# Weight sums of 7-product units, input statistics and the load of 127 rows: a change in where they run and when

## The chip, the cores and the metric

One Trainium2 chip, all 8 cores. Every core runs the same program on its own 2 of the 16 sequences; nothing passes between cores. The metric is the device time of one execution in microseconds, that of the slowest core.

## The reference, cut to what matters

```python
x = L0_attn_x                      # (16, 2048, 1024)
# attention part, applied to _layernorm(x)
xz = x @ W_in.T;  u, z = split(xz, 2)          # 2048 + 2048 channels
u = silu(conv1d(u, conv_w, width 3) + conv_b)
A = -exp(A_proj)
delta = softplus(u @ W_dt.T)
delta_A = exp(delta @ A.T);  delta_B_u = (delta @ B_proj.T) * u
xs_t = delta_A_t * xs_(t-1) + delta_B_u_t      # scan over time
ds_t = ds_(t-1) + u_t * xs_t
y = (xs @ C_proj) * z * ds
x = x + _layernorm(y @ W_out.T)
# feed-forward part: one of 8 matrices, chosen by gumbel argmax
x = x + _layernorm(_layernorm(x) @ W[idx] + b[idx])
```

## The kernel before, in words

**Blocks and stages.** A core works through 8 blocks `it` of 256 time steps of both sequences (512 columns). Blocks 0 to 2 are of a plainer form. Blocks 3 to 7 (`ph` 2 to 6, `blocks(ph)` is `ph + 1`) have four stages each:

- *Input stage*: for m in 0..15 `u_unit(it, m)` on TensorE (L769) makes channel tile m of u, ScalarE adds the middle tap (L1839), VectorE the two outer taps (`taps`, L1129 and L1132), ScalarE the silu (L1821). Between them stand the four output products of the block before (`wo_tile`, L655, at m = 1, 5, 10 and at the end; at m = 0 instead of 1 in block 3) with their statistics (`wo_stats`), the residual sum (`h_sum`) and `h_stats` on VectorE. GpSimd makes the sums of inputs (`u_forms`, L2063 to L2070) and the row constants (`norm`, L2012 to L2022, three tiny instructions).
- *Q stage*, units i = 0..7 (delta), *E stage*, units 8..23 (decay and input units, one after the other), *K stage*, units 24..31 (the state's output product) with the 16 `z_unit`s (L922) between them: two z tiles ahead of unit 24, then one ahead of each unit from 26 on. The Q stage also holds the transposes `h_tile` (L684) and products `ff_tile` (L701) of the feed-forward part of the block before.

**A unit** is two channel tiles by two halves of the sum, made with 7 products (x = 1..7) of 8 matmuls each in place of 8 (`product`, L843). TensorE's order is written out by hand: `su_step(i)` is 1(i), 7(i-1), 2(i), 5(i), 4(i-1), 6(i), 3(i-1), where 7(i-1) is product 7 of the unit before; a lead unit (0, 8, 24) has only 1, 2, 5, 6. ScalarE copies the partial sums out of PSUM in the order copy 1 of unit i, copy 3 of i-1, copy 4 of i-1, copy 2 of i (`su_copy`, L1778), VectorE adds the others (`sum_22`, L1359, and `sum_11`, L1367).

**Weights of a unit** are three tiles of `wr`, roles 0, 1, 2, and half of a tile of role 3 that is formed on the chip ("fourth sum": the second half of role 0 minus the second half of role 2). In the E stage the sums that role 2 needs are loaded, and VectorE makes the fourth one (`form_s4`, L1311). In the Q stage VectorE makes both (`forms_q`, L1298 and L1302, unit i ahead of `sum_22(i-1)`); in the K stage GpSimd makes both (`forms_k`, L2080 and L2084), all eight at the end of its program for the block. Product 6 waits for the first, product 3 for the second.

**The ring.** `wr` holds 10 tiles of 512 KB. Tile n is loaded by SyncE (`load_w`, L2286 to L2309) when tile n-10 has been used, strictly in order. From unit 27 on, role 2 of unit i in the K stage (issued at L2305) takes the place of role 1 of unit i-2, whose last reader is product 4 of unit i-2. Product 4(i-2) stands in step i-1.

**Orders around the change.** On ScalarE copy 1 of a K unit i waits, from 26 on, for `y_pair(i-26)`, as both use the same half of `tmp`; copy 3 of unit i-1 is queued behind it, and product 4(i-1) waits for copy 3. On VectorE one turn q of the K stage is: `sum_22(23+q)`, chunks of the next block's inputs (`x_chunk`, L1116 and L1118, two instructions each: 1, 2, 1, 2, 1, 1 chunks in q = 2..7, none in block 7, which has `bias_parts` in q = 2), `sum_11(23+q)`, `y_pair(q-1)` (L1425), `z_mult` twice (L1417). Ahead of it stand `xs_pair` (L1387), `xh_forms(6)`, `z_mult(0)`, `z_mult(1)`, `xh_forms(7)` (L1345, L1349, L1352; product 5 of unit 24 waits for it), `d_pair(6)` (L1403, L1406), `t_pair(7)` (L1393), `d_pair(7)`.

**Input rows.** The next block's rows are loaded in four parts of 128 rows (`load_x`, L2224) into the two halves of `x1`; `x_stats` (L1078, L1079, L1081) takes their statistics, GpSimd their constants (`norm(1, ...)`). SyncE issues the loads in the E stage, in front of weight tiles E12, E35 and E42 of 56 (the first two parts at E11, after a wait for the last delta), VectorE takes the statistics in the E stage at p = 2, 3, 5, 6. As the rows are shifted by one, the second half of each sequence has only 127 rows for block 7 (`r = min(128, L - lo)`). In the Q stage `x1` holds sums of the delta units.

At the start of the Q stage `product` 6 of unit 0 waits for `forms_q(0)`, which VectorE does after the last `h_sum`; `h_tile(it-1, 0)` stands right behind product 6 on TensorE and waits for all four `h_sum` of that block. `h_sum(3)` waits for `norm(2, c + 3)` on GpSimd. On ScalarE `ff_norm(it-1, 3)` stands behind copy 2 of unit 8.

## Time and profile before

| | us |
|---|---|
| three runs, median | 2686.53 |
| three runs, lowest and highest | 2686.23, 2729.94 |
| the profiled execution, its own time | 2684.25 |
| its span, slowest core (core 3) | 2682.7 |
| spans of the 8 cores | 2665.5 to 2682.7 |
| granted TensorE clock, mean of a core | 0.979 to 0.982 |

The profile is of core 3. Times in the rows count from the start of its span. The input stages of blocks 3 to 7 begin near 953, 1285, 1613, 1941 and 2306 us, the E stages near 1073, 1405, 1733, 2061 and 2430, the last output stage at 2630. "PEclk" 1.00 is 2.4 GHz and 0.50 is 1.2 GHz.

### The profile page before, as it was taken

What the parts mean: (1) busy time and instruction counts of PE and PEld (TensorE: products, weight loads), DVE (VectorE), ACT (ScalarE), POOL (GpSimd) and SP (SyncE); (2) the same over time, 40 slices, a digit from 0 to 9 for tenths busy, and PEclk for the clock granted to TensorE, in tenths of its full rate; (3) what the DMA queues carried; (4) which work ended last, traced back from release to release, by engine and by line L of the source; (5) the groups of instructions that cost most, each with busy time, mean ns of one, the idle gap of its engine ahead of it and who ended that gap; (6) DMA issues with size and microseconds to landing.
All of it is one profiled execution on the core that took longest, in us unless ns stands there. A gap on an engine that the chain in (4) does not pass through costs nothing.

```text
span 2682.7 us, 50886 instructions; the slowest of 8 cores (2665.5 to 2682.7 us)
## 1 busy us (share of the span) xinstructions
PE 2505.8 (93%) x17008; PEld 1656.9 (62%) x17008; DVE 1677.4 (63%) x2523; ACT 837.5 (31%) x1398; POOL 588.2 (22%) x916
## 2 busy tenths in 40 slices
PE   7999999999999999889999899998999779899988
PEld 5544444446444467766677666786667656577864
DVE  6307774336467565796667966678665566666965
ACT  6542210005221035331453213532145221344312
POOL 2101222111113031123401234012340014320042
PEclk9999999999999999999999999999999889999999
DMA  9967899992667644986348763587625667337851
GB/s 211 218 153 182 244 234 206 214 215 54 201 202 171 216 148 133 262 232 210 121 153 265 204 231 101 183 268 200 237 74 191 197 193 208 133 121 218 260 169 44
DMA packets 180689, 501.47 MB, mean 187 GB/s; under 512 B 20820, under 2 KB 20820, under 8 KB 178388
## 3 DMA queue, kind: packets, MB, share of 16 engines
q1 hardware_dynamic: 167620, 457.83, 55.3%
q0 software_dynamic: 12816, 40.38, 10.4%
q8 instruction: 145, 2.38, 0.4%
q14 instruction: 108, 0.88, 0.2%
HBM read 458.27 MB, written 79.71 MB: 201 GB/s over the span
## 4 chain that ended last, share of the span: by engine, by line
PE 73%; DVE 11%; issue 7%; DMA 6%; ACT 2%; SPq 1%; POOL 0%; DVEq 0%; ACTq 0%; POOLq 0%
PE ps L843 25%; PE ps L655 8%; PE ps L922 6%; PE ps L863 6%; PE ps L888 6%; PE ps L877 6%; PE ps L901 6%; PE ps L769 5%; DMA wr<-s_w 4%; PE ps L701 3%; DVE tmp L1129 1%; DVE h L1375 1%; DVE hnT L1349 1%; DVE sm L1078 1%; DMA x<-xt 1%
## 5 line engine op out<-in xcount | busy, mean ns | idle before, releaser
L843 PE MATMUL ps<-act,wr 128*128 128x256 bf16 x5760 | 700.9, 276 | 75.4 <-DMA wr<-s_w 40.2
L843 PEld LDWEIGHTS ps<-act,wr 128*128 128x128 bf16 x5760 | 566.0, 99 | 173.9 <-issue 89.1
L843 PE MATMUL ps<-tmp,wr 128*128 128x256 bf16 x1920 | 240.4, 275 | 14.0 <-ACT h L1778 14.0
L769 PE MATMUL ps<-xnT,wr 128*128 128x258 bf16 x2000 | 233.8, 274 | 13.9 <-DVE tmp L1132 10.9
L922 PE MATMUL ps<-xnT,wr 128*128 128x512 bf16 x1024 | 236.3, 385 | 2.0 <-DMA wr<-s_w 2.0
L2012 POOL TENSOR_SCALAR sm<-sm 128x1 f32<-128x1 f32 x129 | 34.1, 265 | 881.2 <-DVE sm L1081 879.0
L769 PEld LDWEIGHTS ps<-xnT,wr 128*128 128x128 bf16 x2000 | 193.7, 98 | 53.0 <-issue 20.0
L655 PE MATMUL ps<-wo_sb,act 128*128 128x512 bf16 x1024 | 225.9, 379 | 0.0
L1778 ACT ACTIVATE h<-ps 128x256 f32<-128x256 f32 x300 | 112.1, 383 | 333.4 <-PE ps L843 290.4
L843 PEld LDWEIGHTS ps<-tmp,wr 128*128 128x128 bf16 x1920 | 188.5, 99 | 40.2 <-issue 16.5
L922 PEld LDWEIGHTS ps<-xnT,wr 128*128 128x128 bf16 x1024 | 100.3, 98 | 122.2 <-issue 8.3
L1778 ACT ACTIVATE tmp<-ps 128x256 f32<-128x256 f32 x160 | 60.9, 384 | 363.5 <-PE ps L843 310.8
L655 PEld LDWEIGHTS ps<-wo_sb,act 128*128 128x128 bf16 x1024 | 100.1, 98 | 115.9
L1839 ACT ACTIVATE tmp<-ps,cbsb,cwsb 128x512 f32<-128x512 f32 (+1 forms) x128 | 98.0, 766 | 228.7 <-PE ps L769 227.7
L863 PE MATMUL ps<-act,wr 128*128 128x512 bf16 x768 | 167.5, 379 | 0.0
L1437 DVE TENSOR_TENSOR tmp<-ps,act 128x512 f32<-128x512 f32 x48 | 33.2, 692 | 180.4 <-PE ps L888 180.4
L2080 POOL TENSOR_TENSOR wr<-wr 128x1024 bf16<-128x1024 bf16 x40 | 93.2, 2330 | 179.8 <-DMA wr<-s_w 179.6
L863 PEld LDWEIGHTS ps<-act,wr 128*128 128x128 bf16 x768 | 75.0, 98 | 90.0 <-issue 0.5
L1129 DVE SCALAR_TENSOR_TENSOR tmp<-ps,cwsb,tmp 128x512 f32<-128x512 f32 (+1 forms) x128 | 94.3, 737 | 38.7 <-ACT tmp L1839 38.5
L843 PE MATMUL ps<-ffs,wr 128*128 128x256 bf16 x640 | 101.5, 284 | 17.8 <-ACT tmp L1778 17.8
L877 PE MATMUL ps<-wo_sb,wr 128*128 128x512 bf16 x512 | 115.7, 379 | 0.0
L888 PE MATMUL ps<-wo_sb,wr 128*128 128x512 bf16 x512 | 115.7, 379 | 0.0
(202 smaller groups left out, 3698.5 us busy)
## 6 DMA issues: line engine op xcount, KB each, us to landing
wr<-s_w SPq DMA_DIRECT2D x480, 512.0 KB, 6.5
s_w<-wr SPq DMA_DIRECT2D x120, 512.0 KB, 11.5
wr<-s_w SPq DMA_DIRECT2D x240, 256.0 KB, 6.3
wr<-wst POOLq DMA_DIRECT2D x64, 512.0 KB, 15.5
h<-x SPq DMA_DIRECT2D x32, 512.0 KB, 8.4
o<-h SPq DMA_DIRECT2D x31, 512.0 KB, 8.0
h<-wst SPq DMA_DIRECT2D x11, 1024.0 KB, 11.9
x<-x SPq DMA_DIRECT2D x22, 512.0 KB, 8.4
```

The costliest lines, as they stand in the source:

```text
L655: i = e.matmul(bank(b + hf), mt(yy[it], k, g * 128, (g + 1) * 128), wo_sb[:, k * DM + hf * 512:k * DM + hf * 512 + 512], start=(k == 0), s ...
L769: i = e.matmul(bank(b + s)[:, 0:W], wt(n, (m % 2) * 8 + k), xt[:, k, s, :], start=(k == 0), stop=(k == 7))
L843: c = e.matmul(dst, w[:, k * 128:(k + 1) * 128], src[:, at:at + T], start=(k == 0 and x in (1, 2, 5)), stop=(k == 7), skip_group_check=True)
L863: i = e.matmul(bank(dt_bank(it, m)), wt(n, in_half(k)), mt(ud[it], k), start=(k == 0), stop=(k == 15))
L877: i = e.matmul(bank(A_BANK[j % 3]), wt(n, in_half(k)), mt(dl[it], k), start=(k == 0), stop=(k == 15))
L888: i = e.matmul(bank(B_BANK[j % 3]), wt(n, in_half(k)), mt(dl[it], k), start=(k == 0), stop=(k == 15))
L901: i = e.matmul(bank(A_BANK[c_ring(it, m)]), wt(n, in_half(k)), mt(xh[it], k), start=(k == 0), stop=(k == 15))
L922: i = e.matmul(bank(z_bank(it, m)), wt(n, (m % 2) * 8 + k), xt[:, k, :, 1:1 + T], start=(k == 0), stop=(k == 7))
L1129: e.scalar_tensor_tensor(acc, u2[:, :, 0:T], cwsb[:, 3 * m:3 * m + 1], acc, op0=ALU.mult, op1=ALU.add).then_inc(v_conv, 1)
L1778: e.activation(su_sum(i)[:, o:o + T], bank(2 * su_set(i))[:, 0:T], AF.Identity).then_inc(a_s[n], 1)
L1839: e.activation(seqs(slot(xs, u_ring(it, m), NW))[:, s0:2, :], u2[:, s0:2, 1:1 + T], AF.Identity, bias=cbsb[:, m:m + 1], scale=cwsb[:, 3 * ...
L2080: e.tensor_tensor(c[:, HT:2048], c[:, 0:HT], a[:, 0:HT], op=ALU.subtract).then_inc(g_fk, 1)
```

## The change

GpSimd's `forms_k` goes; one VectorE function `forms_su` takes its place and that of `forms_q`. Unit 0's two sums move from behind the last `h_sum` to m = 13 of the input stage. Units 24 and 25 are formed behind `xh_forms(7)` and `d_pair(6)`, units 26 to 31 in turns q = 1..6, behind `sum_22` and ahead of the chunks, `sum_11` and `y_pair`. The loads of the next block's rows move from the E stage to the input stage (behind weight tiles Q1, Q4, Q5), their statistics to m = 5 (two), m = 10 and the end of that stage; GpSimd computes all four constants behind `u_forms(7)` and ahead of `norm(2, c + 3)`. ScalarE's copies into `x1` wait for the last statistics. A load of 127 rows is issued as one of 15 and one of 112. `ff_norm(it-1, 3)` stands one unit later, `o_sum(it-1, 3)` one p later.

```diff
-            if i < 8:
-                e.wait_ge(v_fq, 2 * (8 * (it - 3) + i) + 2)
-            elif i < 24:
+            if 8 <= i < 24:
                 e.wait_ge(v_fe, 16 * (it - 3) + i - 8 + 1)
             else:
-                e.wait_ge(g_fk, 2 * (8 * (it - 3) + i - 24) + 2)
+                e.wait_ge(v_fq if i < 8 else v_fk, 2 * (8 * (it - 3) + i % 8) + 2)
...
                 if x == 6 and not 8 <= i < 24:
-                    e.wait_ge(v_fq if i < 8 else g_fk, 2 * (8 * (it - 3) + i % 8) + 1)
+                    e.wait_ge(v_fq if i < 8 else v_fk, 2 * (8 * (it - 3) + i % 8) + 1)
                 if x == 3:
...
                 else:
-                    e.wait_ge(x_in[t % 2], 16 * (2 * (it - 2) + t // 2 + 1))
+                    e.wait_ge(x_in[t % 2], 16 * (2 * (it - 2) + t // 2 + 1)
+                              + 16 * (t // 2 + 1) * (it == NIT - 1) * (t % 2))
                     a = slot(x1, t % 2, DM)
...
-            def forms_q(it, p):
-
-                q = 2 * (8 * (it - 3) + p)
-                na, nc_, nt = (N[(it - 1,) + su_tile(p, r)] for r in (0, 2, 3))
+                    e.tensor_tensor(y, d[:, 0:HT], a[:, 0:HT],
+                                    op=ALU.subtract).then_inc(done, 1)
+
+            def forms_su(it, i, done):
+
+                q, p = 2 * (8 * (it - 3) + i % 8), i % 8
+                na, nc_, nt = (N[(it - 1,) + su_tile(i, r)] for r in (0, 2, 3))
                 a, c = wslot(na), wslot(nc_)
...
                 e.tensor_tensor(c[:, HT:2048], c[:, 0:HT], a[:, 0:HT],
-                                op=ALU.subtract).then_inc(v_fq, 1)
+                                op=ALU.subtract).then_inc(done, 1)
                 wait_free(e, nt)
-                e.wait_ge(v_fq, q + 1)
+                e.wait_ge(done, q + 1)
                 e.tensor_tensor(wslot(nt)[:, p % 2 * HT:(p % 2 + 1) * HT], a[:, HT:2048],
-                                c[:, HT:2048], op=ALU.subtract).then_inc(v_fq, 1)
+                                c[:, HT:2048], op=ALU.subtract).then_inc(done, 1)
...
                     for m in range(16):
+                        if m in (5, 10) and it + 1 < NIT:
+                            x_stats(it + 1, m // 5 * 2 - 2)
+                            if m == 5:
+                                x_stats(it + 1, 1)
+                        if m == 13:
+                            forms_su(it, 0, v_fq)
                         if m in (int(it > 3), 5, 10):
...
                         taps(it, m)
+                    if it + 1 < NIT:
+                        x_stats(it + 1, 3)
                     wo_stats(it - 1, 3)
                     h_sum(it - 1, 3)
-                    forms_q(it, 0)
                     for i in range(1, 9):
                         if i < 8:
-                            forms_q(it, i)
+                            forms_su(it, i, v_fq)
                         if i in (2, 4, 6):
...
                         form_s4(it, 9 + 2 * p)
+                        if p == 1:
+                            o_sum(it - 1, 3)
                         if p > 0:
...
                             form_s4(it, 10 + 2 * p)
-                        if p == 0:
-                            o_sum(it - 1, 3)
                         if p > 1:
...
                             d_pair(it, p - 1)
-                        if ph < NPH - 1 and p in XSTAT_P:
-                            x_stats(it + 1, XSTAT_P.index(p))
                         sum_11(it, 9 + 2 * p)
...
                     xh_forms(it, 7)
+                    forms_su(it, 24, v_fk)
                     d_pair(it, 6)
+                    forms_su(it, 25, v_fk)
                     t_pair(it, 7)
...
                             sum_22(it, 23 + q)
+                        if 0 < q < 7:
+                            forms_su(it, 25 + q, v_fk)
                         if it + 1 < NIT:
...
                         e.wait_ge(v_xa, xapp(it + 1))
+                        if it + 1 < NIT:
+                            e.wait_ge(v_s[1], 3 * x_ord(it + 1, 3) + 3)
                     elif i < 8:
...
                         su_copy(it, i, 2)
-                        if i == 8:
+                        if i == 9:
                             ff_norm(it - 1, 3)
...
-
-            def forms_k(it, p):
-
-                q = 2 * (8 * (it - 3) + p)
-                na, nc_, nt = (N[(it - 1,) + su_tile(24 + p, r)] for r in (0, 2, 3))
-                a, c = wslot(na), wslot(nc_)
-                wait_weights(e, na)
-                wait_weights(e, nc_)
-                e.tensor_tensor(c[:, HT:2048], c[:, 0:HT], a[:, 0:HT],
-                                op=ALU.subtract).then_inc(g_fk, 1)
-                wait_free(e, nt)
-                e.wait_ge(g_fk, q + 1)
-                e.tensor_tensor(wslot(nt)[:, p % 2 * HT:(p % 2 + 1) * HT], a[:, HT:2048],
-                                c[:, HT:2048], op=ALU.subtract).then_inc(g_fk, 1)
...
                     u_forms(it, 7)
+                    if it + 1 < NIT:
+                        for t in range(4):
+                            norm(1, x_ord(it + 1, t))
                     norm(2, c + 3)
...
                         decay_firsts(it, p)
-                        if it + 1 < NIT and p in XSTAT_P:
-                            norm(1, x_ord(it + 1, XSTAT_P.index(p)))
                         keep_lasts(it, p)
-                    for p in range(8):
-                        forms_k(it, p)
                     continue
...
                     e.wait_ge(v_xa, xapp(it))
+                if r < 128:
+                    e.dma_start(slot(x1, t % 2, DM)[112:r, :],
+                                xin[s, lo + 112:lo + r, :]).then_inc(x_in[t % 2], 16)
+                    r = 112
                 e.dma_start(slot(x1, t % 2, DM)[0:r, :],
...
                         continue
-                    if (tag, j) == ("E", 11):
-                        e.wait_ge(a_ln, 8 * (it - 3) + 8)
+                    if (tag, j) == ("Q", 1):
                         load_x(it + 1, 0)
                         load_x(it + 1, 1)
-                    if (tag, j) in (("E", 34), ("E", 41)):
-                        load_x(it + 1, 2 + (j - 34) // 7)
+                    if (tag, j) in (("Q", 4), ("Q", 5)):
+                        load_x(it + 1, j - 2)
                     if (tag, j) == ("K", 5):
```

## Rows read from the trace of the kernel before

**Rows 1.** Waits of TensorE: us in total, times, longest.

```profile
PE ps L843 <- DMA wr<-s_w: 40.2, 11, 16.1
PE ps L843 <- DVE hnT L1352: 29.0, 8, 6.4
PE ps L843 <- ACT tmp L1778: 17.8, 10, 3.9
...
PE ps L843 <- ACT h L1778: 14.0, 10, 2.5
PE ps L843 <- DVE h L1359: 13.0, 15, 1.3
...
PE ps L843 <- DVE tmp L1359: 6.0, 8, 2.0
```

**Rows 2.** E stages of blocks 5 and 6: us, busy by engine, clock, DMA, GB/s.

```profile
1733.00:1858.00 125.00, 116.20 (x984) 95.74 (x983) 103.51 (x150) 46.00 (x89) 21.88 (x43) 0.99 0.89 259
2061.00:2222.00 161.00, 121.15 (x983) 98.81 (x983) 102.63 (x147) 45.96 (x89) 21.38 (x43) 0.88 0.66 199
```

**Rows 3.** DMA rate in block 6's E stage, 40 slices of 4.0 us.

```profile
GB/s 382 333 178 243 199 101 26 246 167 176 239 25 199 79 161 267 358 164 201 334 318 246 365 98 26 249 175 235 165 25 20 232 317 240 223 312 297 78 96 167
```

**Rows 4.** Start of block 4's E stage on TensorE (start, us; idle before, releaser).

```profile
1420.78 1.91 PE L843 MATMUL ps<-tmp,wr 128*128 128x256 bf16 x16 [2.09 <-ACT h L1778]
```

**Rows 5.** VectorE, first of the three instructions of a row statistic.

```profile
1508.18 0.67 DVE L1078 BATCH_NORM_STATS2 sm<-x 128x6 f32<-128x512 f32 x1
```

**Rows 6.** VectorE line 1352: ns min/median/max.

```profile
L1352 DVE TENSOR_TENSOR hn<-act,hn x10: 292/292/294, 1176.5 to 2539.8; 128x256 bf16<-128x256 bf16 x10
L1352 DVE TENSOR_TENSOR hnT<-act,hnT x10: 292/2152/2232, 1197.4 to 2554.7; 128x256 bf16<-128x256 bf16 x10
```

**Rows 7.** TensorE at block 4's unit 24.

```profile
1536.23 0.37 PE L843 MATMUL ps<-hnT,wr 128*128 128x256 bf16 x1 [6.42 <-DVE hnT L1352]
```

**Rows 8.** The stretch behind that wait, columns as in rows 2.

```profile
1536.00:1542.00 6.00, 5.77 (x29) 4.13 (x30) 5.69 (x6) 0.93 (x3) 0.00 (x0) 0.53 0.00 0
```

**Rows 9.** VectorE, the scan in `d_pair`: busy us, mean ns, idle before.

```profile
L1406 DVE TENSOR_TENSOR_SCAN act<-ones,h 128x1024 bf16<-128x1024 bf16 x35 | 80.2, 2292 | 3.6
```

**Rows 10.** SyncE issues role 2 of unit 27, block 3.

```profile
1224.61 0.33 SPq L2305 DMA_DIRECT2D wr<-s_w  x1
```

**Rows 11.** GpSimd begins unit 27's sums, block 3.

```profile
1229.41 2.12 POOL L2080 TENSOR_TENSOR wr<-wr 128x1024 bf16<-128x1024 bf16 x1 [12.71 <-DMA wr<-s_w]
```

**Rows 12.** VectorE, one weight sum of 128x1024.

```profile
L1311 DVE TENSOR_TENSOR wr<-wr x80: 680/683/694, 1084.5 to 2533.9; 128x1024 bf16<-128x1024 bf16 x80
```

**Rows 13.** VectorE, first instruction of a chunk.

```profile
L1116 DVE TENSOR_TENSOR x<-x,xn x40: 680/693/2623, 879.0 to 2296.2; 128x512 f32<-128x512 f32 x40
```

**Rows 14.** VectorE, `y_pair`, block 3.

```profile
1227.59 1.23 DVE L1425 TENSOR_TENSOR act<-h,tmp 128x1024 bf16<-128x1024 f32 x1 [0.24 <-DVE tmp L1367]
```

**Rows 15.** ScalarE, one copy out of PSUM (page, part 5).

```profile
L1778 ACT ACTIVATE tmp<-ps 128x256 f32<-128x256 f32 x160 | 60.9, 384 | 363.5 <-PE ps L843 310.8
```

**Rows 16.** Chain of waits, two steps of block 3's K stage: start, us.

```profile
1220.10 6.11 PE ps L843 x56
...
1229.71 6.11 PE ps L843 x56
```

**Rows 17.** SyncE issues role 2 of unit 28, block 7.

```profile
2585.99 0.32 SPq L2305 DMA_DIRECT2D wr<-s_w  x1
```

**Rows 18.** GpSimd begins unit 28's sums, block 7.

```profile
2589.49 2.49 POOL L2080 TENSOR_TENSOR wr<-wr 128x1024 bf16<-128x1024 bf16 x1 [6.58 <-DMA wr<-s_w]
```

**Rows 19.** `bias_parts`, block 7: us, VectorE busy, clock, DMA, GB/s.

```profile
2572.90:2581.00 8.10, 7.53 (x12) 1.00 0.62 204
```

**Rows 20.** TensorE at block 4's unit 0.

```profile
1346.98 1.80 PE L843 MATMUL ps<-act,wr 128*128 128x256 bf16 x8 [2.53 <-DVE wr L1298]
```

**Rows 21.** GpSimd, `norm(2, c + 3)` of block 4, first and third.

```profile
1343.71 0.23 POOL L2012 TENSOR_SCALAR sm<-sm 128x1 f32<-128x1 f32 x1 [2.51 <-DVE sm L1081]
...
1344.83 0.26 POOL L2022 TENSOR_SCALAR sm<-sm 128x1 f32<-128x1 f32 x1 [0.18 <-POOL sm L2015]
```

More of the change, by code:

```diff
@@ L37 @@
 XSTAT = (6, 8, 10, 12)
-XSTAT_P = (2, 3, 5, 6)
 def blocks(ph):
@@ L419, in build_program @@
         v_fq = sem("v_fq")
+        v_fk = sem("v_fk")
         v_fe = sem("v_fe")
-        g_fk = sem("g_fk")
         g_fx = sem("g_fx")
@@ L1285, in forms @@
                     o = HT * (src == "B")
+                    y = wslot(N[ph, "Y", p])[:, o:o + HT]
                     wait_free(e, N[ph, "Y", p])
                     e.wait_ge(done, 3 * p + 1)
-                    e.tensor_tensor(wslot(N[ph, "Y", p])[:, o:o + HT], d[:, 0:HT],
-                                    a[:, 0:HT], op=ALU.subtract).then_inc(done, 1)
-            def forms_q(it, p):
-                q = 2 * (8 * (it - 3) + p)
-                na, nc_, nt = (N[(it - 1,) + su_tile(p, r)] for r in (0, 2, 3))
+                    e.tensor_tensor(y, d[:, 0:HT], a[:, 0:HT],
[3 more added lines that the diff above has]
+                na, nc_, nt = (N[(it - 1,) + su_tile(i, r)] for r in (0, 2, 3))
                 a, c = wslot(na), wslot(nc_)
```

## The prediction, made before the changed kernel was run

> **What bounds the kernel now.** First the waits of TensorE over the whole span [rows 1]: here it idles on this core, and these six lines are 120 us. Then the stage windows [rows 2]: TensorE is busy for 116.2 of the 125 us of an E stage, so work that is not on it costs nothing by itself, and each place has to be read for the wait that ends last there. Then the timelines around each wait. The five late blocks repeat the same four places: the start of the Q stage (2.5 us, on VectorE), the start of the E stage (2.1), the end of the E stage (3), and the K stage (some 10). Block 6 stands out: its E stage takes 161 us where block 5's takes 125 [rows 2]. The sum below is made against the profiled execution's 2684.25 us; the median of the runs shown is 2.3 us above it.
>
> **E stage: the load of 127 rows, the statistics, `ff_norm`.** The 40 slices of DMA rate in block 6 hold two places, each of some five slices, with a slice or two near 25 GB/s [rows 3]. 127 x 4 KB are 520 KB; at 25 GB/s that is 21 us, and in the waits the weight tiles queued around it are what TensorE waits for: most of the 40.2 us is this, longest 16.1 [rows 1]. Only block 7's rows have 127, so only block 6 pays. The Trainium skill (DMA: Bandwidth & Descriptors, section on why a DMA increments its semaphore by 16) says that the number of engines of such a load is the largest one up to 16 that divides its rows: 127 would be on one engine, 112 on 16, 15 on 15. By that rule the two new parts cost what other loads do; the 25 GB/s agree with one engine. Without that rule: even if the 15 rows (61 KB) went at 25 GB/s they would take 2.5 us, in the input stage, where the wanted weights are far ahead. I take block 6 down to block 5's time: -36, which has the low clock behind both stalls in it (0.88 against 0.99) [rows 2].
> The statistics are four times two instructions of 0.67 and a small one, 1.6 us each [rows 5], in blocks 3 to 6. The waits on L1359 writing `h` are 13.0 us in 15 [rows 1], all in those blocks: with 6.3 us less on VectorE they go, at worst half: -12. Two megabytes of row loads also leave this stage, whose DMA share is 0.89; of the short waits for weights I take off 2.
> At the start of the E stage TensorE waits for product 4(8) [rows 4]: the copy that it needs is behind `ff_norm(3)`, which waits for GpSimd. One unit later that answer is there. Of the 14.0 us of this releaser [rows 1] five waits are this one: -11, and -2 for the clock. Sum of the E stages: -36 -12 -2 -11 -2 = **-63**. `o_sum(3)` one p later is wanted by nobody before p = 2: 0.
>
> **Start of the K stage.** Line 1352 takes 292 ns in the middle of the E stage and 2152 here, beside GpSimd's sums of 2.12 us [rows 6, 11]. `xh_forms(6)` and `(7)` hold four such instructions, 7.5 us more, and the wait for them is 29.0 us in all [rows 1], 6.42 in block 4 [rows 7]; behind it TensorE runs at 1.2 GHz (granted clock 0.53 over 6 us) [rows 8], which costs 3 us a block. The Trainium skill (SBUF — State Buffer, Who interferes with whom) calls this an exclusive lock: of a VectorE instruction with two SBUF inputs and a GpSimd one that reads SBUF, the later blocks until the other ends; the rows agree, 2.16 being 0.29 and most of 2.12. With no sums on GpSimd all this goes: with L1359's 5 us there, -29 -5 -15 = -49. What is late next: behind `xh_forms(7)` VectorE now has sums 24 and 25 (four of 0.68 [rows 12]), two `d_pair` (2.3 each [rows 9] and 0.5 of small work), `t_pair` of about `y_pair`'s 1.2, a small copy and two `z_mult` of about 0.7: 10.9 us, 2.8 of it new, before `sum_22(24)`. `xh_forms(7)` can end 1.9 us before product 5(24) is through, and product 3(24) comes 6 products of 0.87 us (6.11 / 7 [rows 16]) later: 1.9 + 5.2 = 7.1 of cover for 11.3. I take a wait of 3.9 at product 3(24) in each block, and 1.5 for the clock: +27. Sum **-22**. Bounds: the wait 2 to 6 us, so -31 to -11.
>
> **K stage, units 27 to 31: the new wait on VectorE.** GpSimd waits for the weights beside everything; it waited 12.7 us for unit 27's [rows 11]. VectorE now waits for the same tiles in order, and queued behind are the chunks, `sum_11` and `y_pair`. That closes a loop: product 4(i-2) ends and frees the tile, SyncE loads role 2 of unit i, VectorE forms, does chunks, `sum_11`, `y_pair(i-26)`; that lets ScalarE make copy 1 of unit i and behind it copy 3 of i-1; that releases product 4(i-1). Its length: product 0.87; its end to SyncE's issue 0.1 (1220.10 + 5 x 0.87 = 1224.47 [rows 16], 1224.61 [rows 10]); issue to form 4.8 (1224.61 to 1229.41 [rows 10, 11]); two sums 1.4 [rows 12]; n chunks of two instructions of 0.69, 1.4n [rows 13]; `sum_11`, also 0.69 long, 0.6; `y_pair` 0.2 + 1.2 [rows 14]; two copies of 0.38 and their starts 0.9 [rows 15]. That is some 10.2 + 1.4n. TensorE's own step is 9.6 us (1220.10 to 1229.71 [rows 16]). So each step waits 0.6 + 1.4n: n = 1, 2, 1, 2, 1 gives 12.8 us a block. Where fewer loads run, in block 7, issue to form is 3.5 us [rows 17, 18], and longer steps thin the loads; I take 11. The waits of 3 to 4 us that a late chunk causes now (most of 17.8 [rows 1], 3.3 a block) are swallowed, and so are the chunks' blocked instructions (0.69 becomes up to 2.6 [rows 13]). Net +7.7 in blocks 3 to 6: +31. Block 7 has no chunks, and its loop of 8.9 hides; in its turn 2 `bias_parts` (8.1 us, 6.3 with no GpSimd beside it [rows 19]) now starts behind unit 27's sums: +3. Clock behind waits over 2.5 us: +4. Sum **+38**; bounds: 0, if the tiles come 2 us earlier, and +124, if they come 2 us later and the clock falls at each wait.
>
> **Start of the Q stage.** The wait of 2.53 for `forms_q(0)`, once a block [rows 20], goes as unit 0's sums are made at m = 13; their weights are loaded by then. But `h_tile(0)`, right behind product 6(0), waits for `h_sum(3)`. In block 4 it could start at 1346.98 - 2.53 + 0.87 = 1345.3 [rows 20], and `h_sum(3)` ends a weight sum (0.69 and 0.1) before 1346.98, at 1346.2. GpSimd's `norm(2, c + 3)` began 2.51 us after its last input sum; from first to third instruction it takes 1.4 us [rows 21]. Four such norms now stand ahead: 5.5 less 2.5, 3.0 us later at least. The two sums at m = 13 push the last three taps, hence silu 15 and `u_forms(7)`, by 1.4 us, up to 3 if they meet GpSimd's input sums: 1.5 of it counts. So `h_sum(3)` ends at 1350.7 and `h_tile(0)` waits 5.4, with a few tenths for starts 5.7. Against 2.5 that is +3.2 in blocks 3 to 6 and +1.5 for the clock: +19; block 7 has no such norms: -2. Sum **+17**, bounds 0 and +30. The three statistics at m = 5 and 10 stand while VectorE waits for `wo_tile`, the fourth while it waits for `wo_tile(3)`: 0; without that cover 6.3 us a block. The four row loads on SyncE wait for nothing that is not done, except parts 2 and 3, for statistics of m = 5; the weight tiles behind them are wanted a stage later: 0. Copies into `x1` wait for statistics finished before: 0.
>
> **Sum.** -63 -22 +38 +17 = -30: 2684.25 - 30 = 2654, and on the median's level **2657 us**, own range 2636 to 2686 (chance 0.62).
>
> **Rivals.**
> (1) *The loop does not bite* (0.2). For it: TensorE's wait for these weights is nil now, and DMA has a share near 0.6 in the K stage. Against: SyncE issues role 2 exactly when product 4 has ended. Without the +38: 2657 - 38 = 2619.
> (2) *Slower: the loop decides.* Place: product 4 of units 26 to 30. Price: with 2 us more from issue to form (6.8) a step waits 2.6 + 1.4n, 23 a block; 4 x 12 more than the 11 taken, 12 more in block 7, and a fall of the clock at nearly all of the 20 waits, 1.5 each, some 26 more than counted: 2657 + 86 = 2743. From about 6 us on, one more than the row, the change loses: 1 us costs 4 x 7 and block 7's share. Against: loads get rarer when TensorE waits. 0.12.
> (3) *The 127 rows still hurt*, as two loads on few engines: the +36 come back, 2693. Against: it is moved where the ring is ahead. 0.03.
> The remaining 0.03 are mixtures.
>
> **Chances.** What a measurement tells from no change is 2%, 54 us: faster means under 2633. That is most of rival 1 and a tail of the forecast: 0.19. Slower means over 2740: half of rival 2 and a little more, 0.07. Within: 0.74. The range takes in the forecast, rival 3 and the nearer halves of rivals 1 and 2: 2612 to 2706.
>
> **What would show it.** Right: block 6's E stage at about 120 us and no slices near 25 GB/s; L1352 at 0.29 everywhere; TensorE waiting at L684 for `h_sum` (L1149 before) at 5 us in four blocks, at product 3(24) for L1359 at 4, and for ScalarE's copies into `tmp` five times a K stage at 1 to 4 us, while VectorE's first sum of units 27 to 31 waits 5 us for weights. Wrong: no VectorE wait for `wr` in the K stage (rival 1), or waits of 4 us and more at each product 4 with clock falls (rival 2).

## The result, and the profile after

| | before | after |
|---|---|---|
| median of 4 runs each, us | 2686.38 | 2646.72 |
| lowest, us | 2683.91 | 2641.23 |
| span of the slowest core in the profiled execution, us | 2682.7 | 2639.6 |

The ratio is 0.985, with a 95% interval of [0.983, 0.9869]: 40 us less, under the 2% that counts as a difference here, and 10 us below the forecast of 2657. Now and then an execution of any of these programs is disturbed and takes up to 15% longer; the ratios leave such runs out, medians don't, so below the ratios are compared. Core 3, whose rows stand ahead of the prediction, has the same span after (2639.6) as the slowest core, and the rows here are of core 3. Most line numbers are some lines off the ones before (L843 is now L840, L1359 is L1358, L1778 is L1788).

Waits of TensorE after the change: us in total, times, longest (compare [rows 1]).

```profile
PE ps L840 <- ACT tmp L1788: 34.6, 20, 4.9
PE ps L681 <- DVE h L1147: 28.1, 6, 6.9
PE ps L840 <- DVE tmp L1358: 22.6, 10, 4.2
...
PE ps L840 <- DMA wr<-s_w: 6.7, 7, 1.6
PE ps L840 <- ACT h L1788: 3.9, 6, 0.8
```

Four of the six old groups are gone or mostly gone: the weights (40.2 to 6.7), `hnT` (29.0, no row any more), `h` from VectorE (13.0, none), and ScalarE's `h` fell from 14.0 to 3.9. Three took their place: ScalarE's copies into `tmp` doubled, `sum_22` at the start of the K stage went from 6.0 to 22.6, and the wait for `h_sum` at L681 is new.

The E stages of blocks 5 and 6 (cut between the same points of the work as [rows 2]; same columns) and the DMA rate in the second, 40 slices of 2.9 us (compare [rows 3]):

```profile
1734.50:1853.30 118.80, 115.94 (x1008) 97.77 (x1007) 97.93 (x143) 46.74 (x91) 7.33 (x28) 1.00 0.83 250
2065.00:2182.00 117.00, 114.73 (x997) 96.93 (x998) 96.42 (x142) 46.49 (x90) 7.57 (x28) 1.00 0.83 252
```

```profile
GB/s 378 335 345 15 167 293 263 112 190 349 244 265 289 342 328 210 221 391 249 239 173 294 349 265 69 264 392 207 185 295 389 265 104 253 409 63 286 333 115 155
```

Block 6 takes what block 5 takes, 117 us for 161. One slice is still at 15 GB/s, but in this window TensorE waits for weights once, for 1.1 us. So a low slice alone is no sign of a slow load; several of them, with TensorE waiting for weights behind, were.

VectorE's line 1351 with output `hnT` (ns min/median/max; compare [rows 6]):

```profile
L1351 DVE TENSOR_TENSOR hnT<-act,hnT x10: 291/292/293, 1194.1 to 2503.1; 128x256 bf16<-128x256 bf16 x10
```

Start of block 4's Q stage, TensorE at `h_tile(0)`:

```profile
1351.85 1.01 PE L681 MATMUL ps<-ident,hn 128*128 128x128 bf16 x8 [6.88 <-DVE h L1147]
```

GpSimd ahead of it:

```profile
1342.22 0.67 POOL L2080 TENSOR_TENSOR act<-act 128x256 bf16<-128x256 bf16 x1
1342.98 0.23 POOL L2022 TENSOR_SCALAR sm<-sm 128x1 f32<-128x1 f32 x1
...
1349.95 0.26 POOL L2032 TENSOR_SCALAR sm<-sm 128x1 f32<-128x1 f32 x1 [0.18 <-POOL sm L2025]
```

Five norms of three instructions, one every 1.46 us from 1342.98 to 1350.21: the next block's four first, the one that TensorE waits for last.

The K stage of block 4. First TensorE at product 3(24) and, as two of the waits for a copy, at products 4(27) and 4(30):

```profile
1537.51 1.86 PE L840 MATMUL ps<-act,wr 128*128 128x256 bf16 x8 [4.25 <-DVE tmp L1358]
...
1568.61 0.60 PE L840 MATMUL ps<-ffs,wr 128*128 128x256 bf16 x4 [2.23 <-ACT tmp L1788]
...
1602.30 0.60 PE L840 MATMUL ps<-ffs,wr 128*128 128x256 bf16 x4 [2.27 <-ACT tmp L1788]
```

Then SyncE's issues of role 2 for units 28 and 31, whose sums these two products wait for by way of the loop, and VectorE's first sums of the same units:

```profile
1557.71 0.32 SPq L2304 DMA_DIRECT2D wr<-s_w  x1
...
1591.37 0.32 SPq L2304 DMA_DIRECT2D wr<-s_w  x1
```

```profile
1561.00 0.69 DVE L1297 TENSOR_TENSOR wr<-wr 128x1024 bf16<-128x1024 bf16 x1 [3.57 <-DMA wr<-s_w]
...
1596.45 0.69 DVE L1297 TENSOR_TENSOR wr<-wr 128x1024 bf16<-128x1024 bf16 x1 [5.37 <-DMA wr<-s_w]
```

and VectorE's waits for those tiles over the whole span:

```profile
DVE wr L1297 <- DMA wr<-s_w: 109.0, 25, 6.5
```

This is the loop that the prediction describes: VectorE stops 25 times, 4.4 us each, with the chunks, `sum_11` and `y_pair` queued behind. From issue to sum it is 3.3 and 5.1 us in these two, 3.5 on average over the 25 of this core (the prediction's pair of rows had 4.8).

### The profile page after: what moved, and what is told of

It is laid out like the page before. It is cut to its first block, busy times and chain, and to the rows that moved or that the text cites. A ratio compares the mean times of both kernels' runs of the same rounds, so it can differ in the third digit from the quotient of the medians.

```text
span 2639.6 us, 50896 instructions; the slowest of 8 cores (2629.4 to 2639.6 us)
## 1 busy us (share of the span) xinstructions
PE 2497.7 (95%) x17008; PEld 1653.8 (63%) x17008; DVE 1659.2 (63%) x2603; ACT 838.0 (32%) x1398; POOL 392.6 (15%) x836
## 4 chain that ended last, share of the span: by engine, by line
PE 79%; DVE 8%; issue 5%; DMA 5%; ACT 2%; POOL 1%; SPq 0%; DVEq 0%; ACTq 0%; POOLq 0%
PE ps L840 31%; PE ps L652 7%; PE ps L919 6%; PE ps L860 6%; PE ps L885 6%; PE ps L874 6%; PE ps L898 6%; PE ps L766 5%; DMA wr<-s_w 4%; PE ps L698 4%; DVE tmp L1127 1%; DVE act L1424 1%; DVE tmp L1130 1%; DVE wr L1297 1%; ACT tmp L1849 1%
## 5 line engine op out<-in xcount | busy, mean ns | idle before, releaser
L840 PE MATMUL ps<-act,wr 128*128 128x256 bf16 x5760 | 698.1, 276 | 38.0 <-DVE tmp L1358 22.4
L840 PEld LDWEIGHTS ps<-act,wr 128*128 128x128 bf16 x5760 | 566.7, 99 | 130.8 <-issue 46.6
L840 PE MATMUL ps<-tmp,wr 128*128 128x256 bf16 x1920 | 237.7, 273 | 3.1 <-ACT h L1788 3.1
L1788 ACT ACTIVATE h<-ps 128x256 f32<-128x256 f32 x300 | 115.2, 385 | 290.9 <-PE ps L840 286.6
L840 PEld LDWEIGHTS ps<-tmp,wr 128*128 128x128 bf16 x1920 | 187.5, 98 | 27.6 <-issue 4.4
L1788 ACT ACTIVATE tmp<-ps 128x256 f32<-128x256 f32 x160 | 59.2, 384 | 367.9 <-PE ps L840 184.2
L840 PE MATMUL ps<-ffs,wr 128*128 128x256 bf16 x640 | 98.0, 276 | 33.9 <-ACT tmp L1788 33.6
L1297 DVE TENSOR_TENSOR wr<-wr 128x1024 bf16<-128x1024 bf16 x80 | 54.8, 685 | 106.4 <-DMA wr<-s_w 106.4
```

The costliest lines, as they stand in the source:

```text
L840: c = e.matmul(dst, w[:, k * 128:(k + 1) * 128], src[:, at:at + T], start=(k == 0 and x in (1, 2, 5)), stop=(k == 7), skip_group_check=True)
L1788: e.activation(su_sum(i)[:, o:o + T], bank(2 * su_set(i))[:, 0:T], AF.Identity).then_inc(a_s[n], 1)
```

## The experiments

Twelve kernels, in the order in which they ran; the ones after the fourth were chosen by what the first four had shown.

**Only the split of the load**, in the kernel before (with the count of the wait for these rows to match).

```diff
+                if r < 128:
+                    e.dma_start(slot(x1, t % 2, DM)[112:r, :],
+                                xin[s, lo + 112:lo + r, :]).then_inc(x_in[t % 2], 16)
+                    r = 112
```

> The kernel before, with nothing changed but the load of 127 rows issued as 15 and 112 rows, still in the E stage. Theory: the long load is what stalls block 6, so its E stage falls from 144 us to about 108 and the two slices near 25 GB/s go; 36 us less, 2650 us. Rival (what hurts is that row loads stand in the E stage at all): block 6 stays at 144 us, 2686 us.

Measured: 2648.84 us, ratio 0.9872 [0.9853, 0.9891]. Block 6's E stage (columns as in [rows 2]):

```profile
2053.10:2176.80 123.70, 114.40 (x983) 95.30 (x983) 102.69 (x147) 45.85 (x89) 21.51 (x43) 1.00 0.86 257
```

161.0 became 123.7. Counted as the expectation counts it, from the first product of unit 8 to the first `z_unit`, 144.0 became 106.7. The rival is refuted: the row loads still stand in this stage, and only the slow one is gone. By its ratio this one edit is 34 us (5 either way), nearly as much as the whole change brought (40): the other parts together are worth 6.

**The whole change, but with the 127 rows as one load**, in the new place in the Q and input stages (the four lines above taken out of the changed kernel).

> The changed kernel with 127 rows in one load again, in its new place in the input stage. Theory: the ring is ahead there, so the 21 us of each long load are nearly hidden: at most 5 us more than the changed kernel, 2647 to 2652 us. Rival (the split is what counts, wherever the load stands): 30 to 36 us more, about 2680 us.

Measured: 2656.41 us in the profiled execution, which is also the lowest of five, and no ratio with an interval. The changed kernel's median is 2646.72 and its lowest 2641.23, so the long load costs some 10 to 15 us here. Both the theory (at most 5) and its rival (30 to 36) missed. In block 6's input stage (core 4) VectorE stands for 10 us at the statistic of the late rows, with the taps behind it, and TensorE waits for these:

```profile
1972.11 0.69 DVE L1075 BATCH_NORM_STATS2 sm<-x 128x6 f32<-128x512 f32 x1 [10.09 <-DMA x<-x]
```

```profile
1976.85 5.15 PE L766 MATMUL ps<-xnT,wr 128*128 128x258 bf16 x32 [8.63 <-DVE tmp L1129]
```

DMA rate from 1945 to 1975 us on that core, 40 slices of 0.75 us:

```profile
GB/s 396 358 393 382 377 213 76 33 49 27 22 27 27 27 27 191 213 169 360 410 350 93 27 22 27 27 27 90 350 298 410 257 178 213 25 22 27 27 27 22
```

Through a finer grid the long load shows as a plateau at 22 to 27 GB/s, where others reach 400. On the plateau the DMA share (next to last) is 0.06, one sixteenth:

```profile
1953.00:1956.00 3.00, 2.95 (x27) 2.53 (x26) 2.90 (x6) 2.26 (x4) 0.00 (x0) 1.00 0.06 26
```

In the changed kernel, same core and block, the 15 rows of the first such load land 3.1 us after their issue and its 112 rows 4.4 us.

In the new place TensorE waits 8.6 us once where the E stage lost 37: most of it is hidden, but what is left comes by a way that neither the prediction nor this expectation had named. It isn't weights that are late but the rows' own statistic, which now stands in VectorE's queue ahead of work that TensorE needs.

**The K stage's sums back on GpSimd**, everything else as changed (`forms_k` as before, after the loop of `keep_lasts`).

```diff
-                    forms_su(it, 24, v_fk)
...
-                    forms_su(it, 25, v_fk)
...
-                        if 0 < q < 7:
-                            forms_su(it, 25 + q, v_fk)
```

> The changed kernel with the K stage's weight sums back on GpSimd. Theory (two effects of nearly one size): the last xh_forms are blocked again, line 1351 back at 2.15 us, 20 to 29 us of waits for them and 15 us at the low clock; the wait at product 3(24) and the loop's waits on VectorE go, some 36 us. Sum between -8 and +8 us against the changed kernel. Rival (GpSimd's sums did no harm beyond their own lateness): only the 36 us go, about 2611 us.

Measured: 2637.47, ratio 0.9818 [0.9799, 0.9836], which is 9 us under the changed kernel and about at the edge of what two such ratios tell apart. Waits of TensorE, core 3:

```profile
PE ps L840 <- DVE hnT L1351: 30.3, 8, 6.2
...
PE ps L840 <- ACT tmp L1784: 17.0, 10, 4.5
...
PE ps L840 <- DVE tmp L1358: 9.1, 8, 4.2
```

```profile
L1351 DVE TENSOR_TENSOR hnT<-act,hnT x10: 293/2153/2158, 1196.9 to 2506.0; 128x256 bf16<-128x256 bf16 x10
```

These three are 56.4 us; in the changed kernel the latter two are 57.2 and the first is nil. So the part that gives the change its name, in the order in which it was made, brings nothing: what it frees from contention (0.29 for 2.15 us again) it gives back in two new waits. The order decides this, as the run with the weight sums last shows further down (0.9717).

**The four input norms behind the two that are wanted first.** In the changed kernel, on GpSimd:

```diff
-                    if it + 1 < NIT:
-                        for t in range(4):
-                            norm(1, x_ord(it + 1, t))
                     norm(2, c + 3)
                     norm(3, c + 3)
+                    if it + 1 < NIT:
+                        for t in range(4):
+                            norm(1, x_ord(it + 1, t))
```

> The changed kernel with the four norms of the next block's rows behind norm(3, c + 3) on GpSimd. Theory: the wait at h_tile in blocks 3 to 6 falls from 6.5 us to block 7's 1.1, 4 x 5.4 = 22 us less and 3 more for the clock: about 2622 us. Rival (h_sum is late through VectorE's own extra work, not through the norms): under 6 us less.

Measured: 2612.56, ratio 0.9737 [0.9721, 0.9752], 30 us under the changed kernel, where 25 was expected; the rival is refuted. In block 4 `h_tile(0)` now waits 1.41 us, less than the 2.5 before the change:

```profile
1339.01 0.61 PE L681 MATMUL ps<-ident,hn 128*128 128x128 bf16 x8 [1.41 <-DVE h L1147]
```

Twelve tiny instructions in the wrong place had cost 5.5 us a block, and the clock behind the wait besides. On the mean of the eight cores the five Q stages take 334.2 us instead of 364.8. TensorE's waits in them fell by 22 of these 31 us, and the granted clock rose from 0.96 to 1.00.

**The K stage's order, first try: chunks last.** In each turn: `sum_22`, `sum_11`, `y_pair`, `z_mult` twice, the weight sums, the chunks.

```diff
                             sum_22(it, 23 + q)
+                            sum_11(it, 23 + q)
+                            y_pair(it, q - 1)
+                        if 0 < q < 7:
+                            z_mult(it, 2 * q + 2)
+                            z_mult(it, 2 * q + 3)
+                            forms_su(it, 25 + q, v_fk)
                         if it + 1 < NIT:
                             for k in XAPP_K[q]:
                                 x_chunk(it + 1, k)
```

(the lines that this repeats are taken out further down)

> The changed kernel, except that in each turn of the K stage VectorE does sum_22, sum_11, y_pair and z_mult first, then the two weight sums of the next unit, and the chunks (or bias_parts) last. My theory: the 33.6 us for which TensorE waits on ScalarE's copies into tmp in the changed kernel's trace come from y_pair standing behind the weight sums and the chunks; with y_pair ahead they fall to under 10 us, and with the clock's share the time falls by 25 to 35 us against the changed kernel, to about 2617 (ratio to before 0.974). Rival: the waits move, because TensorE then waits for the sums themselves (the chunks' own 1.4 us now come between two units' sums), at the products that use role 3: waits for DVE wr or for the copies stay at 25 us or more, time 2640 to 2650 (0.983 to 0.987).

**Second try: only the weight sums last**, the chunks where they were.

```diff
                             sum_22(it, 23 + q)
-                        if 0 < q < 7:
-                            forms_su(it, 25 + q, v_fk)
                         if it + 1 < NIT:
...
                             z_mult(it, 2 * q + 3)
+                            forms_su(it, 25 + q, v_fk)
```

> The changed kernel, except that in each turn of the K stage the two weight sums come last, behind the chunks, sum_11, y_pair and z_mult: only the sums move, the chunks stay ahead of sum_11. My theory: the wait for weights is taken out of the path of y_pair, but the chunks are still in it, as they were before the change (its waits for tmp were 17.8 us): of the 33.6 us some 18 stay, and the time is 15 to 20 us under the changed kernel, about 2630 (0.979). Rival (the step is set by something other than the order on VectorE): same time as the changed kernel, 2640 to 2650.

Measured: chunks last 2628.29, ratio 0.9766 [0.9737, 0.9794]; sums last 2613.5, 0.9717 [0.9683, 0.9752]. Both take most of the loop's wait away (waits for the copies on core 3: from 34.6 us to under 4 with the chunks last and to 8.4 with the sums last), but I had ranked them the wrong way round: 23 us and 36 us under the changed kernel, where I had expected 25 to 35 and 15 to 20. The two intervals touch; the K stages of the profiled executions (mean of the eight cores, five blocks) give the same order, 443.9 and 430.4 us, against 468.0 in the changed kernel. VectorE with the sums last, one turn:

```profile
1539.74 0.68 DVE L1297 TENSOR_TENSOR wr<-wr 128x1024 bf16<-128x1024 bf16 x1
1540.53 0.69 DVE L1301 TENSOR_TENSOR wr<-wr 128x1024 bf16<-128x1024 bf16 x1
1541.22 0.42 DVE L1358 TENSOR_TENSOR tmp<-ps,tmp 128x256 f32<-128x256 f32 x1
1541.56 0.68 DVE L1114 TENSOR_TENSOR x<-x,xn 128x512 f32<-128x512 f32 x1
...
1545.18 0.69 DVE L1366 TENSOR_TENSOR tmp<-ps,tmp 128x512 f32<-128x512 f32 x1 [0.74 <-PE ps L840]
```

and with the chunks last:

```profile
1585.49 0.69 DVE L1301 TENSOR_TENSOR wr<-wr 128x1024 bf16<-128x1024 bf16 x1
1586.10 0.68 DVE L1114 TENSOR_TENSOR x<-x,xn 128x512 f32<-128x512 f32 x1
1586.89 0.69 DVE L1116 TENSOR_TENSOR xnT<-x,xn 128x512 bf16<-128x512 f32 x1
1587.50 0.42 DVE L1358 TENSOR_TENSOR tmp<-ps,tmp 128x256 f32<-128x256 f32 x1
1590.14 0.69 DVE L1366 TENSOR_TENSOR tmp<-ps,tmp 128x512 f32<-128x512 f32 x1 [2.23 <-PE ps L840]
```

In neither does VectorE wait for weights any more (no idle time stands before L1297): while the tile is on its way it has other work, and the tile is there when it comes. What differs is where the chunks fall. Between `sum_22` and `sum_11` VectorE waits for TensorE anyway (up to 2.2 us, as the last row shows), so there a chunk is free. Ahead of `sum_22` it delays the copy's partner that TensorE waits for, and the row "PE ps L840 <- DVE tmp L1358" is 35.5 us in 19 waits against 23.1 in 14 with the sums last.

Against the run with these sums on GpSimd (0.9818) the sums-last order on VectorE is 27 us faster (10 either way). Moving the sums off GpSimd is worth something, but only once they no longer stand ahead of released work.

**`ff_norm(3)` back one unit earlier**, in the changed kernel (`i == 9` to `i == 8`).

> The changed kernel with ff_norm(3) back one unit earlier, as it was. My theory: the wait of 2.1 to 2.5 us at product 4(8) comes back once in each of five blocks, and the time rises by 8 to 13 us, to about 2657 (0.989). Rival: with VectorE's input statistics moved in the same change, the answer of GpSimd is there in time anyway: no wait, 2646 (0.985).

Measured: 2659.38, ratio 0.9896 [0.9875, 0.9917], 12 us over the changed kernel, as expected and against the rival, with this row of TensorE's waits back at its old size:

```profile
PE ps L840 <- ACT h L1788: 13.9, 10, 2.3
```

**Norms behind and chunks last together.**

> The run with the four input norms behind norm(3, c + 3) (2612.6, 0.9737) and the chunks-last order of the K stage together. My theory: the two waits lie in different stages, so the gains add: 34 us and 25 to 35 us off the changed kernel, 2578 to 2588 (ratio 0.961 to 0.964). Rival (moving waits, or the second gain is nil): 2605 to 2613 (0.971 to 0.974).

Measured: 2593.43, ratio 0.9645 [0.9611, 0.9679]. The two ratios' gains against the changed kernel's 0.985 add to 0.9653: they do add, in two stages that don't meet. I had expected 0.961 to 0.964, as I had taken the larger gain for the second order.

**Norms behind and sums last together.**

> The four input norms behind norm(3, c + 3) together with the K stage's order in which only the weight sums come last. My theory: the two gains lie in different stages and add: 2646.7 - 34.1 - 33.2 = 2579 (ratio to before 0.9605), 2574 to 2585; the waits of TensorE that remain are the one at product 3(24) (4.1 us a block) and small ones. Rival (the two gains overlap, since with the Q stage 7 us shorter the K stage's weight tiles come later in the ring): 2595 or more.

Measured: ratio 0.9596 [0.9582, 0.9611], lowest 2573.72. 0.9605 was expected.

**The same, with `sum_22(24)` right behind `d_pair(7)`.**

```diff
-                    forms_su(it, 25, v_fk)
                     t_pair(it, 7)
                     d_pair(it, 7)
...
+                    sum_22(it, 24)
                     z_mult(it, 2)
                     z_mult(it, 3)
+                    forms_su(it, 25, v_fk)
```

> The run before, and at the start of the K stage sum_22(24) directly behind d_pair(7) and the small copy, ahead of z_mult(2), z_mult(3) and the weight sums of unit 25. My theory: the wait of 4.1 us at product 3(24) is VectorE's queue, of which 2 x 0.69 (the weight sums) and 1.29 (z_mult) now come later: it falls to 1.4 to 1.8 us, 13 us less over five blocks and up to 5 more by the clock: 2562 to 2568 (0.954 to 0.956). Rival (z_mult or unit 25's weights then are late and TensorE waits for them instead): no gain, 2576 to 2584 (0.960).

Measured: 2571.65, ratio 0.9584 [0.9571, 0.9597], 3 us under the run before, which is within what two ratios tell apart. The rival's mechanism was right; the time lies between its range and the theory's. TensorE now waits one product earlier, at 6(25), for the sums that were put back:

```profile
1504.29 1.01 PE L840 MATMUL ps<-ffs,wr 128*128 128x256 bf16 x4 [4.05 <-DVE wr L1297]
```

The changed kernel's 4.25 has only become 4.05: the sums of unit 25, put last, are now what is late.

**The statistics part undone**, in the changed kernel: row loads, `x_stats` and norms as before the change.

```diff
-                        if m in (5, 10) and it + 1 < NIT:
-                            x_stats(it + 1, m // 5 * 2 - 2)
-                            if m == 5:
-                                x_stats(it + 1, 1)
...
+                        if ph < NPH - 1 and p in XSTAT_P:
+                            x_stats(it + 1, XSTAT_P.index(p))
```

> The changed kernel with one part undone: the input rows' statistics, their norms, and the row loads back in the E stage, in the places they had before (the split of the 127 rows and everything else stay as changed). My theory: this part as made costs more than it brings: its four norms ahead of norm(2, c + 3) and norm(3, c + 3) cost 34 us (the run with these norms moved), the statistics out of the E stage bring 12 to 15. So undoing it gives 2646.7 - 34 + 12 to 15 = 2625 to 2628 (0.977 to 0.979). In the trace: the wait at L681 for h_sum(3) at 0 to 1.5 us, the waits for h from VectorE in the E stage back at 8 us or more. Rival: the statistics in the E stage cost nothing once ff_norm(3) is later, 2612 (0.973). Second rival: the E stage's gain was the larger one, 2646 or more (0.985).

Measured: 2637.43, ratio 0.9821 [0.9808, 0.9835]. Against the changed kernel it is 8 us faster, at the edge of what two ratios tell apart: as made, this part is at best worth nothing. Against the run with the norms behind (0.9737) it is 23 us slower: that is what the statistics, with their norms and row loads, cost in the E stage, and I had 12 to 15. In the profiled executions the five E stages take 521.0 us against 500.3 (mean of the eight cores), and the K stages 3 more. Of these 21 us, 15 are the waits for `h` below and 2 waits for weights; where the rest comes from stays open. Waits of TensorE, core 3:

```profile
PE ps L841 <- DVE h L1359: 14.0, 15, 1.3
```

**Only `sum_22(24)` ahead of the two `z_mult`**, with the sums of unit 25 left in place.

```diff
+                    sum_22(it, 24)
                     z_mult(it, 2)
                     z_mult(it, 3)
```

> The best order so far (norms behind, weight sums last) and at the start of the K stage sum_22(24) only ahead of z_mult(2) and z_mult(3), with the weight sums of unit 25 left where the change put them, since TensorE's product 6(25) comes before product 3(24) and would wait for them. My theory: the wait of 4.1 us at product 3(24) loses the 1.29 us of the two z_mult: 2.9 us, five times 1.3 is 6.5 us, with the clock up to 8: 2566 to 2569 on the level of the run with 0.9596 (ratio 0.9565 to 0.9575). Rival (the z products behind product 3(24) then wait for the z_mult that empty their bank): the 1.3 us come back there, ratio 0.9590 to 0.9600.

Measured: ratio 0.9529 [0.9476, 0.9582], lowest 2561.91. Product 3(24) waits as worked out:

```profile
1504.27 1.03 PE L840 MATMUL ps<-act,wr 128*128 128x256 bf16 x8 [2.97 <-DVE tmp L1358]
```

Five times 1.2 us are 6; the ratio says 18 less than without it, with an interval of 14 us either way. Two things account for most of the rest. Four of the kernel before's times on which this ratio rests are 2697 to 2699 us, the other four 2681 to 2684; against those four the ratio is 0.956, close to the expected 0.9565, and the gain some 9 us. And in the profiled executions the five K stages take 420.2 us against 430.6 (mean of the eight cores): 6 us of that are waits, and the granted clock in them rose from 0.973 to 0.987. This is the fastest version of all: some 4.4% under the kernel before.

## Why the prediction was right, and where not

The time stayed within 2%, as the likeliest case had it, and gains and losses fell in the four places named. The forecast of 2657 was 10 us too high. Stage by stage, as the mean of the eight cores in the two profiled executions, five blocks together (Q from product 1(0) to the first product of unit 8, E from there to the first `z_unit`, K from there to the end of the last product; us):

| | before | after | change | forecast |
|---|---|---|---|---|
| Q stages | 345.9 | 364.8 | +18.9 | +17 |
| E stages | 566.5 | 502.1 | -64.4 | -63 |
| K stages | 462.8 | 468.0 | +5.2 | +16 |
| all the rest | 1300.0 | 1300.1 | +0.1 | 0 |

So the 10 us are the K stage's. A single core strays from this: core 3 alone has -69.6 in the E stages (572.6 and 503.0), +17.0 in the Q stages (347.6 and 364.6), +6 in the K stages and some 3 in the rest. By the prediction's own terms:

- **Block 6's load, -36.** Right: 34 +- 5 by its ratio, and 37.3 between the two windows (161.0 and 123.7). In the run with one long load it is a plateau at 22 to 27 GB/s and a DMA share of 0.06, one sixteenth; as 112 and 15 rows it lands in 3 to 5 us. By the rule of the Trainium skill (DMA: Bandwidth & Descriptors, section on why a DMA increments its semaphore by 16) 127 rows are on one engine. This trace agrees.
- **Statistics out of the E stage, -12 and -2, and `ff_norm(3)`, -11 and -2.** Right together: between the run with only the split and the changed kernel, which differ in the E stage by these two parts (and `o_sum(3)`, counted at 0), the E stages fall by 28.2 us (530.3 and 502.1, mean of the eight cores), and the terms say 27. Each undone alone costs more or the same: 23 us by two ratios for the statistics, 12 for `ff_norm(3)`. These two don't simply add. All 13.0 us of waits on L1359 [rows 1] went, where the term had 12.
- **Start of the K stage, -22: its gain oversized.** The wait of 3.9 us at product 3(24) came, as 4.0 to 4.3 in every block (the prediction's own lengths, 11.3 less 7.1, say 4.2), and the contention went. In waits the two `sum_22` rows (6.0 and 22.6) and `hnT` (29.0 to 0) give -12 us, where the terms without the clock (-29 -5 and 5 x 3.9) give -14.5. The step that failed is the clock: 3 us a block behind the old wait and 1.5 behind the new one. The granted clock in the 6 us behind the wait is 0.64 before and 0.65 after (mean of five blocks and eight cores), and 0.95 over the K stages in both. Nothing was gained there, and 7.5 us had been counted.
- **Loop of units 27 to 31, +38: its loss oversized.** The mechanism is confirmed wait by wait. With each unit's own time from issue to form in place of 4.8, the formula gives for products 4(26) to 4(30) of block 3 waits of 1.9, 3.1, 0, 1.7 and 0.9 us; measured are 2.0, 3.1, 0, 1.8 and 1.0. In block 4 it gives 0, 1.9, 0.2, 1.9 and 2.3, against 0, 2.2, 0.2, 1.9 and 2.3. Over blocks 3 to 6 of all eight cores, 136 of these 160 products come out within 0.3 us, and nearly all the others waited less. The step that failed is the size of "issue to form": 11 us a block were taken, which stands for 4.4 us, and the four blocks of core 3 have 3.6 on average (2.6 to 5.3), hence 6.6 us of waits a block. That the 4.8 came from a single pair [rows 10, 11] is only a small part of the error: in the kernel before, the 20 pairs of the same blocks average 4.3, with which the formula gives 10.3 us a block. After the change the tiles land sooner. The prediction named an effect that would do this ("longer steps thin the loads"), together with block 7's 3.5, and took off 1.8 us a block for it, where 6.2 were needed; whether it is the reason was not tested. Block 7's +3 was right (its wait went from 1.6 to 4.9), and the change for the copies is +17 in all (17.8 and 34.6).
- **Both K terms together, +16.** Measured +5, and +9 by the run with GpSimd's sums. Behind that stand two errors in opposite directions, of some 20 us in the loop and some 10 at its start. That the sum came out as near as it did is in part luck.
- **Start of the Q stage, +17.** Right in sum. The wait is 6.5 to 6.9 us in blocks 3 to 6, not 5.7: in block 4 the four norms take 5.8 (4 x 1.46) and the input sums ahead of them end 2.0 us later against product 1(0), not 1.5. TensorE's waits rose by 15 us where the terms without the clock have 11, and the clock cost some 4 where 6 were counted: these two misses cancel.
- **Rivals.** "The loop does not bite" (2619) is refuted by 25 waits for weights in VectorE's row. The slower rival had its turning point at about 6 us from issue to form; only single ones reach 5. "The 127 rows still hurt" is refuted by the windows.
- **What would show it.** "No slices near 25 GB/s" was a poor sign: one at 15 GB/s is there in an E stage where TensorE waits 1.1 us for weights. Which product waits and for how long were the good ones.

## What to carry to other kernels

A forecast of a mixed change is made edit by edit, for the name of a change says little about what it is worth: here a load split by rows gave 34 us, moving sums off a contended engine gave nothing in the order first made and 27 in a better one, and an order of four tiny norms took away 30. When work that waits for a DMA is moved into an in-order queue, first place all that is already released ahead of it, and put filler (the chunks) in the gap in which that queue waits for the critical engine anyway, not in front of what the critical engine waits for. The length of a loop through a DMA is taken from many issue-to-use pairs, and even their mean holds only for the pace at which they were read: it was 4.3 us before the change and 3.6 after. And a term for the clock needs many waits too, on several cores: the stretch behind a single one says little.

## What I had not expected of the hardware

- Contention between VectorE and GpSimd costs a short instruction up to nearly the whole length of the other's. Of the ten of L1352 [rows 6] the median is 2.15 us with GpSimd's sums of 2.12 beside them and 0.29 without, and no wait at all for `hnT` is left. The Trainium skill (SBUF — State Buffer, Who interferes with whom) has it as an exclusive lock, and the rows agree: putting the sums back brought it back. An instruction that comes while the other is under way waits only for what is left of it, as the first one of the same function shows before the change (ns min/median/max):

```profile
L1345 DVE TENSOR_TENSOR hnT<-act x10: 397/770/2054, 1194.7 to 2551.3; 128x512 bf16<-128x512 bf16 x10
```

- The clock behind a wait falls about as far for a wait of 4.1 us as for one of 5.1, but from one wait to the next it differs widely. Over 40 waits each, at `hnT` before (5.1 us on average) and at product 3(24) after (4.1), the granted clock in the 6 us behind is 0.64 and 0.65 on average, and single ones lie between 0.50 and 0.78. Three stretches of core 3 after the change (columns as in [rows 2]): around the 6.88 us wait of block 4's Q stage, at the lower of the two levels, and behind the waits at product 3(24) in blocks 4 and 7.

```profile
1350.00:1356.00 6.00, 4.15 (x24) 3.19 (x25) 2.70 (x4) 1.23 (x2) 0.21 (x1) 0.50 0.00 1
1537.50:1543.50 6.00, 5.99 (x26) 3.03 (x27) 3.58 (x5) 0.00 (x0) 0.00 (x0) 0.74 0.89 319
2514.60:2520.60 6.00, 6.00 (x20) 2.79 (x21) 3.43 (x5) 0.00 (x0) 0.00 (x0) 0.53 0.13 50
```
